# Context columns kept on chip and chunks run ahead; VectorE copies the last two units' turned blocks, last exponentials in three pieces

## The edit

The context comes a second way, with its columns along the partitions (`ctxT_d`), and is loaded once into the tile `vT`, where the values are written over it chunk by chunk. The chunk loads, GpSimd's sums and TensorE's transposes of the context are gone. ScalarE sums the columns with an accumulating copy in place, and writes the mean row into `kvg[0:1]`, so the tile's other rows move by one. Keys and values of chunk 0 are made inside the first attention, those of chunk 1 in front of the loop, and iteration i makes those of chunk i + 2. At the start the constants are smaller, the first weights come in two halves, and 18 filler matmuls stand where 28 stood. In the last two units VectorE copies nearly all turned blocks, and unit 31's exponentials are three instructions (half, quarter, quarter).

```diff
+def on_vector(u, c):
+    return c == 0 or u == LAST - 1 or (u == LAST and c < 3)
...
 # SyncE
-            sp.wait_ge(pe_step, WABS)
             sp.wait_ge(got_rope[1], 16)
-            chunk(0)
-            chunk(1)
+            for b in range(B):
+                for c in range(CH):
+                    sp.dma_start(vT[:, c, b * NKEY:(b + 1) * NKEY], columns_d[:, c, b * NKEY:(b + 1) * NKEY]).then_inc(ld_cT, 16)
             sp.dma_start(w0b[:, :], w0b_d).then_inc(ld_w0b, 16)
...
-            for c in range(2, 6):
-                chunk(c)
             key_rows(0)
-            chunk(6)
-            chunk(7)
             key_rows(1)
+            sp.dma_start(w1[:, :], w1_d).then_inc(ld_w1, 16)
             sp.wait_ge(st_kv, 32)
             for j in range(WIN):
-                sp.dma_start(kvg[j * GQ:(j + 1) * GQ, :, :], kv_scr[:, j, :].rearrange("(g i) k -> i g k", i=GQ))\
+                sp.dma_start(kvg[1 + j * GQ:1 + (j + 1) * GQ, :, :], kv_scr[:, j, :].rearrange("(g i) k -> i g k", i=GQ))\
                   .then_inc(ld_kvg, 16)
-            sp.dma_start(w1[:, :], w1_d).then_inc(ld_w1, 16)
-            sp.wait_ge(kvm_ready, 2)
-            sp.dma_start(kvg[GK:GK1, :, :], kvm[:, :, :]).then_inc(ld_kvg, 16)
...
 # ScalarE
+            def mean(b, c):
+                act.wait_ge(ld_cT, 16 * B * CH)
+                keys = vT[:, c, b * NKEY:(b + 1) * NKEY]
+                act.activation(keys, keys, ACT.Copy, accum_out=mT[:, CH * b + c:CH * b + c + 1]).then_inc(means, 1)
...
             key_cat(0)
             key_rows(1)
+            mean(0, 0)
+            mean(0, 1)
             key_cat(1)
             exponentials(0)
             for n in range(4):
                 weights_vo(n)
+                if n in (1, 2):
+                    mean(1, n - 1)
...
-                for k, z in enumerate((zall[:, u:u + 1], zlast[:, :])):
-                    keys = slice(k * NKEY, (k + 1) * NKEY)
+                for k, z in enumerate((zall[:, u:u + 1], zlast[:, 0:1], zlast[:, 1:2])):
+                    keys = (slice(0, NKEY), slice(NKEY, NKEY * 3 // 2), slice(NKEY * 3 // 2, KEYS))[k]
...
-                for c in range(1, 4) if unit < LAST else (1, 3):
-                    columns16(unit, c)
+                for c in range(1, 4):
+                    if not on_vector(unit, c):
+                        columns16(unit, c)
...
 # VectorE
             for i in range(NC):
                 scan(i, 0)
                 scan(i, 1)
                 read_out(i, 0)
+                if i + 2 < NC:
+                    key_maxima(i + 2)
+                read_out(i, 1)
+                if i + 2 < NC:
+                    scaled_keys(i + 2)
                 if i + 1 < NC:
-                    key_maxima(i + 1)
-                read_out(i, 1)
-                if i + 1 < NC:
-                    scaled_keys(i + 1)
-                largest(i)
+                    largest(i + 1)
...
+                if unit == LAST - 1:
+                    for c in range(1, 4):
+                        columns16(unit, c)
+            columns16(LAST, 1)
             columns16(LAST, 2)
...
 # TensorE
+            pe.wait_ge(ld_kvg, 16 * WIN)
             weighted_latents(0)
             weighted_latents(1)
-            prob_columns(4)
-            prob_columns(5)
             attended(0)
-            prob_columns(6)
-            prob_columns(7)
+            pe.wait_ge(wvo_sb, 3)
+            pe.wait_ge(kvm_ready, B)
+            pe.wait_ge(bk3_ready, 2)
+            pe.wait_ge(ld_w1, 16)
+            keys(0)
+            for n in range(4, 8):
+                prob_columns(n)
             weighted_latents(2)
             weighted_latents(3)
             attended(1)
+            values_of(0, 0)
+            values_of(0, 1)
             columns(1)
+            key_columns(0)
...
             for i in range(NC - 1):
-                turned(i + 1)
-                key_columns(i)
-                keys(i + 1)
-                values_of(i + 1, 0)
-                values_of(i + 1, 1)
+                key_columns(i + 1)
+                if i + 2 < NC:
+                    keys(i + 2)
+                    values_of(i + 2, 0)
+                    values_of(i + 2, 1)
                 first_sum(i)
                 read_rows(i + 1)
-            key_columns(NC - 1)
...
-            for unit in range(UNITS):
+            for unit in range(LAST):
                 for c in range(4):
...
             for c in range(4):
-                weighted(UNITS - 1, c)
+                weighted(LAST - 1, c)
+            turned_over(LAST, 0)
+            for c in range(1, 4):
+                turned_over(LAST, c)
+                weighted(LAST, c - 1)
+            weighted(LAST, 3)
```

More of the change, by code:

```diff
@@ L64, with on_vector_until @@
 KT_AT = 25880
+VT_AT = KT_AT + KEYS
+HALF_A = H // 2 * (QC + KVC)
 UNITS = B * H
 LAST = UNITS - 1
-def adds(c):
-    per = NC // B
-    return c // per * (per + 1) + max(c % per, 1)
+def on_vector(u, c):
+    return c == 0 or u == LAST - 1 or (u == LAST and c < 3)
+def on_vector_until(n):
+    return sum(on_vector(k // 4, k % 4) for k in range(n + 1))
 class Chain:
@@ L152, in perceiver_kernel @@
         phase()
-        w_uqT = take([H, QC])
-        w_ukT = take([H, KVC])
+        w_abs = [(take([H // 2, QC]), take([H // 2, KVC])) for _ in range(2)]
         w_kvcT = take([D])
@@ L186, in perceiver_kernel @@
         mask = take([NG, GK1])
-        sc = take([NG, GK1])
         mx = take([NG])
         mT = take([B * CH])
+        assert at[0] <= VT_AT
         phase(g_at)
@@ L196, in perceiver_kernel @@
         phase()
-        cs = take([2, CT, D])
-        phase()
-        kvm = take([NG, KVC], rows=1)
+        krow = take([B, WIN, 2 * KVC])
+        assert at[0] <= W0A
+        phase(qall_at)
+        w_vo = take([PAIRS, D])
         taken = [0]
@@ L236, in perceiver_kernel @@
         cx_at = at[0]
-        cx = take([CT, D])
-        cT = take([CH, CK])
+        at[0] += 2 * CT * D
         kmx = take([CT * H])
@@ L272, in perceiver_kernel @@
         zall = take([UNITS])
-        zlast = take([1])
+        zlast = take([2])
         mxs = take([3, 4])
@@ L330, in perceiver_kernel @@
         pe_step = sem("pe_step")
[L331 to L332 removed]
+        (QLAT, WABS, MLAT, DLAT, DLIN, DBC, Q_PS, Q_TR, ON_TR, Q_MADE,
+         KEYS_MADE, VALUES_MADE, OA_TR, LOGITS) = range(1, 15)
         added_out = sem("added_out")
@@ L338, in perceiver_kernel @@
         ld_segg = sem("ld_segg")
-        ld_w0a = sem("ld_w0a")
+        ld_w0a = [sem(f"ld_w0a{k}") for k in range(2)]
         ld_w0q = sem("ld_w0q")
-        csum = sem("csum")
-        ld_cs = [sem(f"ld_cs{k}") for k in range(2)]
+        ld_cT = sem("ld_cT")
+        means = sem("means")
         got_rope = [sem(f"got_rope{k}") for k in range(2)]
@@ L549, in _ @@
             sp.wait_ge(st_bc, 16)
-            for n in range(4):
+            for n in range(DS):
                 inputs(n)
-            context(1)
-            for i in range(1, NC):
-                if i + 1 < NC:
[L555 to L558, removed]
             sp.wait_ge(th_done, 2)
@@ L611, in _ @@
                 pool.wait_ge(got_rope[b], 16)
[L613 to L625, removed]
             pool.wait_ge(ld_w1, 16)
-            pool.wait_ge(ln_rows, 4)
+            pool.wait_ge(scored, 8)
             pool.tensor_copy(bk3[0:S3, :], b_k[0:S3, :]).then_inc(bk3_part, 1)
@@ L731, in _ @@
             act.activation(selb[:, :], selector, ACT.Copy).then_inc(identb_ready, 1)
+            columns(0)
             act.wait_ge(ld_w0q, 16)
             act.activation(w_qall[0:QC, :, KVC:2 * KVC], w_qr[0:QC, :, :], ACT.Copy).then_inc(wq_made, 1)
[L734 to L738, removed]
+            act.wait_ge(wabs, 1)
+            act.activation(w_qall[0:QC, 0:8, 0:KVC], bank(4, 0, 512, 0, QC).rearrange("p (h k) -> p h k", h=8), ACT.Copy)\
                .then_inc(wabs_sb, 1)
-            columns(0)
             act.wait_ge(pe_step, QLAT)
             act.activation(q_cT[0:QC, :], bank(7, 0, T, 0, QC), ACT.Copy).then_inc(qlat_sb, 1)
+            act.wait_ge(wabs, 2)
+            act.activation(w_qall[0:QC, 8:16, 0:KVC], bank(5, 0, 512, 0, QC).rearrange("p (h k) -> p h k", h=8), ACT.Copy)\
+               .then_inc(wabs_sb, 1)
+            act.wait_ge(pe_step, WABS)
+            act.activation(w_kcat[:, :, KVC:2 * KVC], bank(6, 0, CH * R).rearrange("p (c r) -> p c r", c=CH), ACT.Copy)\
+               .then_inc(wabs_sb, 1)
             def window_columns(b, f):
@@ L821, in _, with values_of, integers, key_columns @@
             latent_columns(3)
-            columns(1)
[L826 to L831, removed]
+            def values_of(i, m):
+                act.wait_ge(v_ps, 2 * i + 2)
+                act.activation(vT[:, m, i * CK:(i + 1) * CK], bank(m if i else 2 + m, 0, CK), ACT.Identity, bias=b_v[:, m:m + 1])\
+                   .then_inc(v_sb, 1)
+            tq_f = tq.rearrange("p a b -> p (a b)")
+            def integers(i):
```

(119 more changed lines are left out.)

216 lines of the change are left out of this document (67 added, 149 removed).

## What the kernel has to compute

```python
# layer 0: a windowed latent attention over the context; a query whose
# window holds no key takes the mean of all keys
x = x + L0_xattn(x, ctx, seg)     # kv_c = ctx @ W_kvc; 9 keys around seg per query
x = x + L0_attn(x)                # state-space block: conv, gate, scan over 16 states
x = x + L0_ffn(x)
# layer 1: 16 heads of 16, keys and values quantised to 8 bits
x = x + L1_xattn(x, ctx)          # kv = ctx @ Wkv + bkv; s = max|.|/127 per head row
x = x + L1_attn(x)                #   of k, per column of v; p rounded to 0..255
x = x + L1_ffn(x)                 # shared and routed experts
```

## Where the time went without the edit

| what | value |
|---|---|
| median of 3 runs | 495.3 us (493.67 to 495.8) |
| the profiled execution | 492.2 us, span 490.4 us |
| busy TensorE, VectorE | 418.6 us (85%), 370.8 us (76%) |
| busy ScalarE, GpSimd | 311.8 us (64%), 135.4 us (28%) |
| chain that ended last | VectorE 34%, TensorE 29%, issue 15%, DMA 10%, ScalarE 6%, GpSimd 5% |

### Its profile

The page is one execution under the profiler, slowest core; times in us unless marked ns, Lnnn a source line. Parts: engine busy times, 40 slices in busy tenths (PEclk is TensorE's granted clock), DMA queues, the critical chain, the costliest instruction groups (busy, mean ns, idle before and its releaser), DMA issues.

```text
span 490.4 us, 9583 instructions
## 1 busy us (share of the span) xinstructions
PE 418.6 (85%) x3919; PEld 318.3 (65%) x3959; DVE 370.8 (76%) x577; ACT 311.8 (64%) x397; POOL 135.4 (28%) x182
## 2 busy tenths in 40 slices
PE   8889629895999899889966998899899989878897
PEld 4778528672665555446643777777777777765586
DVE  5437720485899999976787999999999999823443
ACT  2343413248777777624567999999999999951120
POOL 4145500206466666600002333332111111100000
PEclk9999868998899999999995999999999999989999
DMA  8866850502122221027197444445554444000000
GB/s 301 328 274 197 104 215 1 215 1 88 64 66 64 64 67 64 1 86 318 46 393 303 173 175 172 173 194 216 217 235 178 173 173 174 1 3 0 1 0 22
DMA packets 14966, 67.94 MB, mean 139 GB/s; under 512 B 6170, under 2 KB 9034, under 8 KB 11850
## 3 DMA queue, kind: packets, MB, share of 16 engines
q1 hardware_dynamic: 14346, 63.79, 35.4%
q0 software_dynamic: 576, 3.54, 1.9%
HBM read 66.16 MB, written 1.15 MB: 137 GB/s over the span
## 4 chain that ended last, share of the span: by engine, by line
DVE 34%; PE 29%; issue 15%; DMA 10%; ACT 6%; POOL 5%; POOLq 0%; SPq 0%; DVEq 0%; ACTq 0%
DVE arena L1301 15%; DVE w L1301 7%; DMA arena<-in_context 4%; DVE arena L1311 4%; PE ps L1619 4%; PE ps L1910 3%; POOL vrow L620 3%; DVE arena L1192 2%; PE ps L1626 2%; DMA arena<-arena 2%; DMA arena<-ks_scr 2%; DMA arena<-in_rope,arena 2%; PE ps L1536 2%; PE ps L1730 1%; PE ps L1602 1%
## 5 line engine op out<-in xcount | busy, mean ns | idle before, releaser
L1301 DVE CUSTOM_DVE_ANT_0 arena<-ps,arena 128x1024 f32<-128x1024 f32 x88 | 108.3, 1280 | 0.7 <-PE ps L1790 0.6
L1790 PE MATMUL ps<-arena 128*128 128x512 bf16 x216 | 69.3, 387 | 22.4 <-DVE arena L1301 18.8
L1818 PEld LDWEIGHTS ps<-cst,arena 128*128 128x128 f32 x512 | 64.7, 143 | 27.4 <-ACT arena L967 2.3
L1818 PE MATMUL ps<-cst,arena 128*128 128x128 f32 x512 | 79.6, 280 | 3.1 <-ACT arena L976 3.1
L962 ACT ACTIVATE arena<-arena 128x4096 uint8<-128x4096 f32 x21 | 78.0, 3713 | 5.4 <-POOL arena L703 5.2
L1831 PE MATMUL ps<-vrow,arena 128*128 128x16 f16 x1024 | 60.5, 169 | 0.0
L1831 PEld LDWEIGHTS ps<-vrow,arena 128*128 128x128 f16 x1024 | 54.1, 97 | 1.6
L976 ACT ACTIVATE arena<-ps 128x512 f32<-128x512 f32 x95 | 49.6, 586 | 6.4 <-PE ps L1831 3.4
L1301 DVE CUSTOM_DVE_ANT_0 w<-ps,arena 128x1024 f32<-128x1024 f32 x40 | 49.6, 1279 | 3.1 <-DMA arena<-ks_scr 3.1
L699 POOL TENSOR_SCALAR arena<-arena 128x1 f32<-128x1 f32 x32 | 11.8, 368 | 138.2 <-DVE arena L1301 138.2
L1830 PE MATMUL ps<-vrow,arena 128*128 128x16 f16 x760 | 49.8, 170 | 0.0
(11 more groups left out here) (271 smaller groups left out, 754.8 us busy)
## 6 DMA issues: line engine op xcount, KB each, us to landing
arena<-ks_scr SPq DMA_DIRECT2D x16, 2048.0 KB, 8.1
arena<-in_context SPq DMA_DIRECT2D x16, 512.0 KB, 3.4
arena<-in_w SPq DMA_DIRECT2D x1, 4488.0 KB, 13.7
w<-in_w SPq DMA_DIRECT2D x1, 2927.0 KB, 13.9
arena<-in_w0b SPq DMA_DIRECT2D x1, 2560.0 KB, 10.9
arena<-in_w SPq DMA_DIRECT2D x1, 2048.0 KB, 8.3
arena<-bc_scr SPq DMA_DIRECT2D x16, 128.0 KB, 3.5
arena<-in_fill SPq DMA_DIRECT2D x1, 2048.0 KB, 7.4
```

The lines of the kernel that those rows point to most:

```text
L1301: dve.tensor_tensor_reduce(s_sb[slot][:, keys], ps[:, 2 * (c % 2):2 * (c % 2) + 2, :].rearrange("p a n -> p (a n)"), ksb[h % 2][:, keys], ...
L1790: mm = pe.matmul(bank(2 * (c % 2) + m, 0, 512), qz[h // 8][:, h % 8, b * L:(b + 1) * L], kT[:, h // 8, k:k + 512], start=True, stop=True)
L1818: mm = pe.transpose(bank(4 + n % 3, k * P, P), words[:, w:w + P], ident)
```

## A guess before measuring

Four places were taken to be bounded differently, the scan loop by VectorE at 11.9 us a chunk. The terms 10 - 1 + 1 + 4 + 1.5 + 4 = 19.5 us off 495.3 gave 476 us, range 469 to 483.

## Measured

New time over old: 0.972, so faster.

The changed kernel takes 480.3 us (median of 4 runs, 479.88 to 481.16) where the kernel before, timed beside it, takes 494.5 us (492.17 to 495.8). The ratio is 0.972, with a 95% interval from 0.968 to 0.976. A later set of runs gave 482.0 us (480.21 to 485.33) against 494.9 us, ratio 0.975 (0.970 to 0.980).

What follows compares the result with a forecast made beforehand.

Steps and rivals of the forecast that it cites:

- First attention: Ahead of and in the first attention: weighted sums at 57 instead of 71.1, less 3.9 us for chunk 0's keys, leaving 10 us.
- State-space front: Between first attention and scan loop: chunk 0's value products cost about 1 us, transposes dropped in the input projection return 1 us.
- Scan loop: In the loop bound by VectorE: 4 us from four instructions leaving it, 1.5 us from a shorter first wait for keys.
- The value maximum: In the scan loop on VectorE: one chunk's value maximum leaves for an idle place, 1.2 us of the 4 us.
- The first iteration: At the scan loop's start: the wait for its keys gets 1.5 us shorter.
- Tail: End of the second attention: with unit 30's copies on VectorE, the last product ends near 435 instead of 439.0, 4 us.

## Looking back

### Why the prediction was right, and where it was not

The forecast was 476 us with a range of 469 to 483; measured were 480.3 us. The direction and the two places that pay were right, the saving in the scan loop was not. The range of 7 us to either side left room for that: the loop alone came out 6.1 us worse than forecast.

**Main cause.** The gain comes from the first attention. TensorE used to idle 10.4 us there for an 8 KB row of mean keys, which was queued behind a 2.9 MB load of weights. In the changed kernel the weighted sums start at 57.4 us instead of 71.1, and 8.8 of those 13.7 us reach the residual. That the row's place in the queue was a true wait was measured by itself: in the kernel before, with nothing changed but the row issued ahead of the weights, the sums started 5.6 us sooner and the kernel took 488.8 us instead of 494.3. The other 8 us of the start come with the earlier means (the mean row was ready at 54.7 us instead of 60.8) and the earlier projections and gathers (issued from 42.9 us instead of 50.9); no run tells those two apart. The page "DMA: Bandwidth & Descriptors" of the Trainium skill (section "Queues, rings and completion order") says that each DMA engine consumes its descriptors in ring order; the trace agrees, the row landed with the end of the big load, 10.3 us after its issue, and 2.0 us after it when it stood ahead.

**First attention: 10 us forecast, 8.8 measured.** The start was forecast at 57 and came at 57.4. The price of chunk 0's keys on TensorE was forecast at 3.9 and was 3.9. What was missed is the clock: 3.7 us of idle time stood ahead of the sums, the granted clock behind it was 0.64, and the first attended product took 5.6 us. At full clock it takes 3.7, and in the kernel before, also behind idle time, it took 4.4. So 1.2 us against the kernel before are lost there. With 12 filler matmuls in the idle time it took 3.7, and the second residual addition and the first scan started 2.7 us sooner. The remaining idle time had the same kind of cause as the old one: gathers behind the weights in one queue. With the weights issued behind the gathers, the sums started at 54.2 and no long idle time was left, but the product still took 5.4 us, chunk 0's keys waited 0.5 us for what follows the weights, and the kernel took 480.0 us against 482.0, within the spread. So the idle time alone does not explain the clock; that keeping TensorE busy there restores it is shown.

**State-space front: no net change forecast.** 1 us was to be lost to chunk 0's value products and 1 us to come back from dropped transposes. It came out so: counted from the residual, the convolution on VectorE started 0.9 us later than before, and the first scan 0.1 us sooner.

**Scan loop: 5.5 us less forecast, 0.6 us more measured.** This is the step that failed, in three parts.

- Four VectorE instructions for one chunk, the key maximum, the reciprocal, the scaling and the value maximum, were to leave the loop for 4 us. The value maximum (1.2 us) was counted wrongly. Moving each chunk's maximum one iteration ahead dropped it from behind the last read-outs, where nothing waited for it; between the first scan and the last read-outs (the two additions behind the last scans) there are seven of them in both kernels, and from those read-outs to the next stage it took 4.1 us before and 4.3 after. That is 1.2 us that was never on the path.
- The other 2.9 us did leave the seventh iteration (9.0 us instead of 11.9), and 2.2 of them came back in the eighth. With the key work gone VectorE reached its last scans sooner, while GpSimd was still making their inputs and adding up the state before. The pair of scans took 7.95 us instead of 5.7. With that addition cut to one column they took 5.84 us, and the one-column addition itself took 2.18 us, as long as the scan beside it. The kernel's time showed nothing of the 2 us (481.2 us), since its last stages ran at a lower clock. The page "SBUF — State Buffer" of the Trainium skill (section "Who interferes with whom") states that a VectorE instruction with two inputs in SBUF contends with a GpSimd instruction that reads SBUF, and that this contention is an exclusive lock. The trace agrees: scan, addition and scan stand one behind another, 2.1 to 2.2 us each.
- The first iteration was to wait 1.5 us less for its keys. It waited 1.25 us more (3.09 instead of 1.84). The dropped transposes of the context had stood just ahead of the key products, and they had taken up the time at low clock (0.50 from 122.4 to 124.6 us). With them gone TensorE idled 7.8 us instead of 5.6 and ran the products at a granted clock of 0.69, the first group in 3.21 us instead of 1.89. With 28 filler matmuls in that place the iteration took 13.9 us instead of 15.8. Against the 14.6 of before that is 0.7 us less, nearly half of the forecast's 1.5. The page "Advanced Engine Details and Errata" of the Trainium skill (section "Clock Domains") notes that TensorE's clock is gated to 1.2 GHz when it is idle; the trace agrees, the granted clock was 0.82 over the idle stretch (108.0 to 115.7 us) and 0.69 over the work behind it, where it came back up.

**Tail: 4 us forecast, 3.1 measured.** Counted is the stretch from the start of unit 31's exponentials to the reciprocal behind it. The mechanism held: unit 30's copies run beside unit 31's exponentials, which ended at 423.2, and the last products 3.6 us later. With the old tail put back alone the stretch took 10.6 us instead of 7.8. The forecast had 2.5 us from the end of the exponentials to the end of the products; the last copy on ScalarE came only 2.1 us behind its exponentials, since TensorE turned unit 31's first block only at 422.6, behind VectorE's last copy of unit 30. The whole time with the old tail, 487.7 us, was higher than the tail alone explains, and the rest is open.

**The sum.** 8.75 + 0.08 - 0.58 + 0.90 + 3.06 - 0.01 gives the 12.2 us of the spans; the 0.9 fell between loop and tail and was not forecast. From the forecast's 19.5 us to these 12.2: the loop gave 6.1 less (5.5 expected, -0.6 had), the first attention 1.25 less, the tail 0.9 less, and 1.0 came that was not forecast. That the unforecast 0.9 between loop and tail made up for the tail's miss is chance; what brought it stays open.

### What to carry to other kernels

Look first for a small transfer that the busiest engine waits for and read what was issued ahead of it on the same queue: in the kernel before, one exchanged order was worth 5.4 us. When work is taken off an engine that bounds a loop, ask in the last iteration what it will now run into; here GpSimd's inputs and sums, until then mostly hidden, took back 2.2 of 2.9 us. And when transposes are dropped ahead of a product on the path, look at the granted clock of that product, as idle time there may not be free: with fillers in two idle stretches, the work behind them took 2.7 and 1.9 us less.

### What the runs showed of the hardware beyond that

- A GpSimd addition of 128 x 1 elements took 2.18 us beside a VectorE scan, against 2.35 us for 128 x 1,024 elements where the addition had started first. Its length in the trace was its wait.
- By the rows, the same exclusion costs VectorE time in the steady iterations of both kernels too. In a pair of 5.7 us the first scan took 3.5 us and the second 2.3; the first starts about 1 us behind a GpSimd addition of 2.35 us, and the difference is about what is left of that addition. No run took the addition away there.
- Nine small gathers took 10.6 us to issue behind a 2.9 MB load and 5.1 us ahead of it; single issues stood for 3.4 and 2.4 us behind it. So here the load ahead delayed not only the gathers' data, but also the program of the engine that issued them.
- Executions of one kernel differed by 1.3 to 8.3 us, and the longer ones mostly had the lower mean granted clock (480.2 us at 0.964, 485.3 us at 0.954 for the changed kernel). In a stretch of 10 us with the same work it was 0.66 in the changed kernel and 0.51 with the old tail put back, and the residual behind it came 2.4 us later.
